# Expert tiles on ScalarE's queue, awaited weight pieces, later second copies of z, an own last buffer, and the closing norms in two halves

## The chip, the core and the metric

The kernel runs on one core of a Trainium2 chip. The core has five engines that run their own instruction streams and meet only at semaphores: TensorE (PE; its weight loads are shown apart as PEld), VectorE (DVE), ScalarE (ACT), GpSimd (POOL) and SyncE (SP, which here only issues DMAs). Sixteen DMA engines carry what SP, ACT and POOL issue. The metric is the device time of one launch in microseconds, median of three runs.

## What is computed

A cross-attention layer and a mixture of eight experts, in float32, on 32 x 128 = 4096 tokens of width 256. Cut to what matters:

```python
x = x + attention(layernorm(x), ctx) @ Wo + bo           # 16 heads of 64, context 32 x 128 x 192
z = layernorm(x)
top2_vals, top2_idx = top_k(z @ Wg + bg, 2)              # 8 experts, two per token
scores = softmax(top2_vals)
h = gelu(z @ W1[e] + b1[e])                              # 256 -> 1024, exact gelu
y = h @ W2[e] + b2[e]                                    # 1024 -> 256
out = x + layer_norm(z + sum_of_two(scores * y), gamma, beta)
```

## The kernel before, in words

The tokens go through two programs, one after the other, with a barrier of all engines between them.

**Attention** (`attention`) takes the tokens in eight groups `g` of 512 (NG = 8, GB = 4 tiles of 128) and each group in eight steps `m` of two heads. The order is written out by hand, engine by engine, in a function `turn(g)` of each; turns 0, 1 and the last are straight code, those between are a loop. A group's second norm, z, and its routing (logits, the two best experts, the place of each token's row in its experts' regions) are made one turn later. POOL scales the probabilities in every step (L566) and has extra work at fixed steps: at `NORM_STEP` 3 `normalise_out` writes z of the group before, two copies of each token (k = 0, 1: one row for each of its two experts; L523), and then `normalise_in` the next group's x; at step 4 it adds the bias to the residual; at step 5 it adds beta to x2; `SCATTER_STEPS` spread eight indirect DMAs (L559) that write the 2 x 512 rows of z to `routed_in`. PE transposes z at step 4 of the same turn (`transpose_routed`, L1025) and waits there for `z_ready`. `SPLIT_STEPS` spread over a turn the splitting of one expert's weights into a high and a low part, eight pieces of 512 columns (`split`, L547 and L549); SP stores each piece to `w_split` in DRAM (`store_piece`, L398). There are two piece buffers, so piece n waits until piece n-2 has been stored.

In the last turn SP issues the load of expert 0's weights (`Ring.load`, L182 to L187: two broadcasts of the biases and four loads of 1 MB) between two piece stores. After the last turn comes an epilogue for the last group: VectorE (L888) and POOL (L601) write its z into the same buffer z, so both wait for all the scatters of the group before; then logits, picks, `places` (L832), eight scatters, the tables of slots, and padding rows.

**Experts** (`experts`) runs 71 slots `s` (SLOTS) of 128 rows. Tables made on the chip give for each slot the row of its tile in `routed_in` (`x_row`), the expert's buffer and the count that the weights' semaphore must have reached (`need`). Two experts' weights fit (RING = 2): SP loads expert e as soon as the last slot of expert e-2 is done. PE's step `s`: transpose the tile of slot s+1 (`transpose_inputs`, L1367), output product of slot s-1, transpose the hidden tile of slot s, hidden product of slot s+1 (`hidden`), which waits for `need`. ACT makes high parts and gelu, VectorE the low parts, the bias and y (L1303).

POOL's step `s` in the experts, in this order on one queue:

```python
add_rows(s - 2, j)         # waits for y; indirect DMA adds y into sum_dram (L1178)
weigh_bias(s - 1, 1 - j)   # b2 * weight (L1186)
keep_meta(s, j)            # waits: pool.wait_ge(added, s * 16 - 16); copies weight and token out of the tile
load(s, j)                 # DMA of the tile of slot s + 2 into the same buffer (L1202)
```

So the tile of slot s+2 is asked for only after the add of slot s-2 has landed. The first two tiles are loaded by SP after the barrier (L1156).

The **tail** reads the sums back (eight DMAs of 512 KB, L1169) and norms them in four parts of two groups: VectorE the statistics and the reciprocal root (`scale`), ACT the normalising, gamma half by VectorE (L1342) and half by POOL (L1235), and POOL issues eight DMAs that add into `out` (L1231).

Of the kernel before, what the change touches and what calls it, by code (L numbers as in the profile page):

```python
# [18 lines left out]
F32 = mybir.dt.float32  # L19
# [8 lines left out]
P = 128  # L28
# [3 lines left out]
GB = 4  # L32
# [17 lines left out]
LOADED = 6 * 16  # L50
CONSTS = 10
TILE_BITS = 7
# [10 lines left out]
SPLIT_STEPS = {0: [0], 1: [1], 2: [2], 4: [3], 5: [4], 6: [5, 6], 7: [7]}  # L63
# [84 lines left out]
def build(nc, x, ctx_in, Wq, Wk, Wv, Wo, bo, Wg, bg, W1, b1, W2, b2, gamma, beta, out):  # L148
# [5 lines left out]
    with ExitStack() as whole:  # L154
        def keep(name, shape, dt):
# [4 lines left out]
        tables = Tables(keep)  # L160
        ring = Ring(nc, whole, keep, w_split, b1, b2)

        attention(nc, x, ctx_in, Wq, Wk, Wv, Wo, bo, Wg, bg, beta, flat, sum_dram, routed_in,
                  W1, W2, w_split, ident, cells, ring, tables)
        experts(nc, routed_in, ident, cells, ring, tables, sum_dram, gamma, flat)


class Ring:
# [9 lines left out]
    def load(self, eng, e):  # L178

        r = e % RING  # L180
        at = slice(r * WIDE, r * WIDE + WIDE)
# [3 lines left out]
        eng.dma_start(self.w1_lo[:, at].bitcast(F32), self.w_split[4 * e + 1]).then_inc(self.came, 16)  # L185
        eng.dma_start(self.w2_hi[:, at].bitcast(F32), self.w_split[4 * e + 2]).then_inc(self.came, 16)
        eng.dma_start(self.w2_lo[:, at].bitcast(F32), self.w_split[4 * e + 3]).then_inc(self.came, 16)  # L187
# [53 lines left out]
def attention(nc, x, ctx_in, Wq, Wk, Wv, Wo, bo, Wg, bg, beta, out, sum_dram, routed_in,  # L241
              W1, W2, w_split, ident, cells, weights, tables):
    with ExitStack() as ctx:
# [26 lines left out]
        xin, xn = sb("xin", [P, GB, D]), sb("xn", [P, GB, D])  # L270
# [60 lines left out]
        numbered = sem("numbered")  # L331
# [18 lines left out]
        def earlier(letter, m, by, end=""):  # L350

            return (f"{letter}{(m - by) % NM}{end}", 1 if m < by else 0)

# [8 lines left out]
        def _(sp):  # L362
# [16 lines left out]
            def store_z(g):  # L379
                row = g * GT if isinstance(g, int) else sp.snap(g * GT)  # L380
                sp.wait_ge(z_ready, g + 1)
                sp.dma_start(sum_dram[bass.ds(row, GT), :].rearrange("(b p) d -> p b d", p=P), z[:, :, 0, 0:D]).then_inc(z_stored, 16)
# [25 lines left out]
            def turn(g, more=True):  # L408
# [11 lines left out]
                if more:  # L420
                    next_x(g + 2 if isinstance(g, int) else sp.snap(g + 2))
                store_piece(g, 3)
                if not last:
                    load_w1(after)
                if not first:
                    store_x2(ago)
                store_piece(g, 4)
# [7 lines left out]
                store_piece(g, 5)  # L435
                store_piece(g, 6)
                store_piece(g, 7)
# [26 lines left out]
            for half in piece_stored:  # L464
                sp.wait_ge(half, NG * (PIECES // 2) * 32)

        @block.gpsimd
        def _(pool):
# [45 lines left out]
            def normalise_out(g):  # L514
# [6 lines left out]
                for k in range(2):  # L521
                    for b in range(GB):
                        last = pool.tensor_scalar(z[:, b, k, 0:D], x2[:, b, :], rstd[:, GB + b:GB + b + 1], shift[:, GB + b:GB + b + 1], ALU.mult, ALU.add)  # L523
                last.then_inc(z_ready, 1)
                number(g)

            def number(g):

                pool.tensor_copy(z[:, :, :, D + 1:D + 2].rearrange("p b k n -> p (b k) n"),
                                 ids[:, bass.ds(g, 1), :, :].rearrange("p g b k -> p (b k) g")).then_inc(numbered, 1)  # L530

            def add_beta(g):

                pool.wait_ge(z_ready, g + 1)
                pool.tensor_tensor(x2[:, :, :], x2[:, :, :], beta_all[:, :].unsqueeze(1).to_broadcast([P, GB, D]),
# [15 lines left out]
            def scatter(g, picks):  # L551
# [6 lines left out]
                for b, k in picks:  # L558
                    pool.indirect_dma_start(  # L559
                        out=routed_in, out_offset=bass.IndirectOffsetOnAxis(ap=places[:, b, k:k + 1], axis=0),  # L560
                        in_=z[:, b, k, :], in_offset=None).then_inc(scattered, 16)
# [7 lines left out]
            def turn(g):  # L569

                for m in range(NM):
# [5 lines left out]
                    if m == RESIDUAL_STEP and not is_first(g):  # L577
                        residual(g)
# [20 lines left out]
            pool.wait_ge(scattered, (16 * 2 * GB) * (NG - 1))  # L599
            for b in range(GB):  # L600
                pool.tensor_scalar(z[:, b, 1, 0:D], x2[:, b, :], rstd[:, GB + b:GB + b + 1], shift[:, GB + b:GB + b + 1], ALU.mult, ALU.add)  # L601
# [860 lines left out]
```

## Time and profile before

| what | value |
|---|---|
| median of 3 runs | 1288.81 us (1285.56 to 1290.82) |
| the profiled execution, its own time | 1290.24 us |
| its span, first to last instruction | 1287.1 us |
| PE busy | 1071.6 us, 83% |
| VectorE, ACT, POOL busy | 53%, 45%, 54% |
| mean granted TensorE clock | 0.932 |

The span is cut by the program into start (to about 60 us), attention (to about 655), the change of programs (PE runs again at 677.5), experts (to 1224.4) and tail. Busy shares say little across these; each part has its own limit. Times below are microseconds from the start of the span. PEclk is the granted TensorE clock as a share of its upper level, 2.4 GHz; 0.50 is the lower level, 1.2 GHz. An idle time in brackets names what released the engine.

### The profile page before, as it was taken

Reading aid. Unit: us, or ns where it says so; the run is one execution under the profiler, and the core shown is the slowest. Engines: PE = TensorE matmul, PEld = TensorE weight load, DVE = VectorE, ACT = ScalarE, POOL = GpSimd, SP = SyncE. Lnnn points to the kernel's source line nnn. Section 1 sums busy time; section 2 is a strip of 40 time slices with the busy share of each in tenths; the row PEclk is TensorE's granted clock in tenths of the full one; section 3 lists DMA queues with packets and bytes.
Section 4 is the critical chain, followed back from the end, with each engine's and each line's share of the span. In section 5 each row is a group of like instructions: output and inputs, shape, how many; then the busy total and the mean of one; then the engine's idle time right before and its main releaser. Section 6 shows DMA issues by size and latency. Waiting matters only on the chain. (4 is left out here: it accounts for less than half of the span.)

```text
span 1287.1 us, 27314 instructions
## 1 busy us (share of the span) xinstructions
PE 1071.6 (83%) x8003; PEld 935.0 (73%) x8004; DVE 680.3 (53%) x1604; ACT 576.5 (45%) x1346; POOL 689.3 (54%) x1011
## 2 busy tenths in 40 slices
PE   0899998998989899898518979979879979799900
PEld 0688787887878788787417969968769869689800
DVE  5465565765656576556534535535435435355563
ACT  1576565665657566565303323323223323234322
POOL 3445667667776766776533534534535444445423
PEclk9999999999999999999858989989889989899955
DMA  8133343444434243242635252255252343422256
GB/s 261 66 115 116 115 148 111 141 143 130 141 121 162 98 139 139 98 150 78 253 99 185 37 179 37 41 175 156 64 179 37 82 134 83 137 37 41 31 160 108
DMA packets 84632, 152.09 MB, mean 118 GB/s; under 512 B 12240, under 2 KB 53968, under 8 KB 80496
## 3 DMA queue, kind: packets, MB, share of 16 engines
q1 hardware_dynamic: 63632, 115.50, 25.6%
q0 software_dynamic: 17760, 31.08, 12.8%
q10 hardware_dynamic: 3200, 5.00, 1.3%
q8 instruction: 22, 0.36, 0.1%
q14 instruction: 18, 0.15, 0.0%
HBM read 86.33 MB, written 65.22 MB: 118 GB/s over the span
## 5 line engine op out<-in xcount | busy, mean ns | idle before, releaser
L566 POOL TENSOR_TENSOR probs<-probs,row_rec 128x512 f32<-128x512 f32 x128 | 132.9, 1041 | 148.3 <-DVE row_rec L777 148.2
L840 DVE TENSOR_REDUCE neg_max<-s_ps 128x4 f32<-128x512 f32 x128 | 82.5, 686 | 180.0 <-PE s_ps L960 179.8
L1356 PE MATMUL yo_ps<-w_hi,hT_hi 128*128 x568 | 170.6, 300 | 5.4 <-issue 4.2
L1257 ACT ACTIVATE hid<-hid 128x512 f32<-128x512 f32 x142 | 89.7, 632 | 170.3 <-DVE hid L1298 170.3
L655 ACT ACTIVATE probs<-s_ps,neg_max 128x128 f32<-128x128 f32 x512 | 147.3, 386 | 38.8 <-DVE neg_max L840 38.8
L1357 PE MATMUL yo_ps<-w_lo,hT_hi 128*128 x568 | 163.7, 288 | 0.0
L1358 PE MATMUL yo_ps<-w_hi,hT_lo 128*128 x568 | 163.5, 288 | 0.0
L193 POOL TENSOR_TENSOR cells<-cells 128x1 f32<-128x1 f32 x190 | 37.6, 198 | 200.8 <-DMA sum_dram<-y,token 147.3
L1252 ACT ACTIVATE hT_hi<-ht_ps 128x512 fp32r<-128x512 f32 x142 | 77.2, 596 | 147.8 <-PE ht_ps L1396 147.8
L1178 POOL DMA_INDIRECT sum_dram<-y,token x71 | 116.9, 1646 | 28.6 <-DVE y L1303 14.5
L1298 DVE TENSOR_TENSOR hid<-h_ps,b_all 128x512 f32<-128x512 f32 x142 | 98.2, 692 | 57.2 <-PE h_ps L1358 39.0
L1356 PE MATMUL h_ps<-w_hi,rT_hi 128*128 x284 | 119.2, 420 | 1.4 <-DVE rT_lo L1284 1.1
L1356 PEld LDWEIGHTS yo_ps<-w_hi,hT_hi 128*128 128x128 f32 x568 | 112.0, 197 | 10.0 <-issue 9.6
L1358 PE MATMUL h_ps<-w_hi,rT_lo 128*128 x284 | 113.1, 398 | 0.0
L1357 PE MATMUL h_ps<-w_lo,rT_hi 128*128 x284 | 112.6, 396 | 0.0
L1357 PEld LDWEIGHTS yo_ps<-w_lo,hT_hi 128*128 128x128 f32 x568 | 112.1, 197 | 0.0
L1358 PEld LDWEIGHTS yo_ps<-w_hi,hT_lo 128*128 128x128 f32 x568 | 111.5, 196 | 0.0
L1289 DVE TENSOR_TENSOR hT_lo<-ht_ps,hT_hi 128x512 fp32r<-128x512 f32 x142 | 91.5, 686 | 35.9 <-ACT hT_hi L1252 35.9
L776 DVE TENSOR_REDUCE row_sum<-probs 128x4 f32<-128x512 f32 x128 | 87.6, 685 | 37.8 <-ACT probs L655 35.3
L1202 POOL DMA_DIRECT2D tile<-routed_in x69 | 41.5, 601 | 93.7 <-issue 93.7
L1284 DVE TENSOR_TENSOR rT_lo<-rt_ps,rT_hi 128x256 fp32r<-128x256 f32 x71 | 30.2, 425 | 108.1 <-ACT rT_hi L1247 108.1
L1186 POOL TENSOR_TENSOR b2w<-b_all,weight 128x256 f32<-128x256 f32 x71 | 84.2, 1186 | 3.3 <-PE h_ps L1358 3.3
(178 smaller groups left out, 2772.3 us busy)
## 6 DMA issues: line engine op xcount, KB each, us to landing
stage<-in_L_ffn_W SPq DMA_DIRECT2D x16, 1024.0 KB, 6.6
w_split<-piece_hi SPq DMA_DIRECT2D x64, 256.0 KB, 2.2
w_split<-piece_lo SPq DMA_DIRECT2D x64, 256.0 KB, 2.4
w_hi<-w_split SPq DMA_DIRECT2D x16, 1024.0 KB, 9.5
w_lo<-w_split SPq DMA_DIRECT2D x16, 1024.0 KB, 11.9
tile<-routed_in POOLq DMA_DIRECT2D x69, 129.0 KB, 2.4
xin<-in_x SPq DMA_DIRECT2D x8, 512.0 KB, 3.6
x_bo<-in_x SPq DMA_DIRECT2D x8, 512.0 KB, 3.8
```

The lines of the kernel that those rows point to most:

```text
L566: pool.tensor_tensor(probs[:, m % 2, a, :, :], probs[:, m % 2, a, :, :], row_rec[:, a, :].unsqueeze(2).to_broadcast([P, GB, P]), ALU.mult) ...
L655: last = nc.scalar.activation(probs[:, m % 2, a, b, :], s_ps[:, a, b, :], ACT.Exp, bias=neg_max[:, a, b:b + 1])
L776: link(nc.vector.tensor_reduce(row_sum[:, a, :], probs[:, m % 2, a, :, :], AX_X, ALU.add))
L840: nc.vector.tensor_reduce(neg_max[:, a, :], s_ps[:, a, :, :], AX_X, ALU.max, negate=True).then_inc(maxed, 1)
L1178: pool.indirect_dma_start(out=sum_dram, out_offset=bass.IndirectOffsetOnAxis(ap=token[:, j:j + 1], axis=0), in_=y[:, j, :], in_offset=None ...
L1186: pool.tensor_tensor(b2w[:, j, :], b2_all[:, bass.ds(at, D)], weight[:, j:j + 1].to_broadcast([P, D]), ALU.mult).then_inc(b2w_ready, 1)
L1257: nc.scalar.activation(hid[:, 512 * a:512 * a + 512], hid[:, 512 * a:512 * a + 512], ACT.Gelu).then_inc(h_ready, 1)
L1289: nc.vector.tensor_tensor(hT_lo[:, 4 * a:4 * a + 4, :], ht_ps[:, a, :, :], hT_hi[:, 4 * a:4 * a + 4, :].bitcast(F32), ALU.subtract).then_i ...
L1298: nc.vector.tensor_tensor(hid[:, 512 * a:512 * a + 512], h_ps[:, a, :], b1_all[:, bass.ds(ats[a], 512)], ALU.add).then_inc(h_biased, 1)
L1356: mm(out, a_hi, b_hi, start=start, stop=False)
L1357: mm(out, a_hi, b_lo, start=False, stop=False)
L1358: return mm(out, a_lo, b_hi, start=False, stop=stop)
```

## The change

It has five parts.

1. **Tiles by ScalarE.** `keep_meta` and `load` move from POOL to ACT: after the high part of the inputs of slot s+1 ACT copies weight and token of that slot into a table `meta` with a place for every slot, and at the end of its step issues the tile of slot s+3. POOL keeps the bias product and the adds; the token's number is copied there when the add before has landed. VectorE's output now waits itself for the add two slots back. The first two tiles are loaded by SP at the end of the attention program, after the last scatter.
2. **Weights in awaited pieces.** `Ring.load` issues the two broadcasts, waits for both, and then loads eight halves of 512 KB, each issued when the one before has landed. LOADED goes from 6 x 16 to 10 x 16.
3. **Second copies a step later.** `normalise_out` writes only the first copies and then signals `z_ready`; `second_rows` writes the other four at step 4. The pieces of the weights move a step later from piece 3 on, and SP's stores and loads with them; the load of expert 0 now stands behind piece 3.
4. **Own last buffer.** The last group's z goes to `z_last`, which lies over `xin` and `xn`, so VectorE and POOL no longer wait for the scatters of the group before. `places` still does.
5. **Tail.** Two halves of four groups instead of four parts of two; gamma by VectorE alone.

```diff
-LOADED = 6 * 16
+LOADED = 10 * 16
+TAIL = NG // 2 * GB
...
-SPLIT_STEPS = {0: [0], 1: [1], 2: [2], 4: [3], 5: [4], 6: [5, 6], 7: [7]}
+SPLIT_STEPS = {0: [0], 1: [1], 2: [2], 5: [3], 6: [4, 5], 7: [6, 7]}
...
-        eng.dma_start(self.w1_hi[:, at].bitcast(F32), self.w_split[4 * e + 0]).then_inc(self.came, 16)
...
+        done += 32
+        for n, to in enumerate((self.w1_hi, self.w1_lo, self.w2_hi, self.w2_lo)):
+            for half in range(2):
+                eng.wait_ge(self.came, done)
+                cols = slice(half * (WIDE // 2), half * (WIDE // 2) + WIDE // 2)
+                at = slice(r * WIDE + cols.start, r * WIDE + cols.stop)
+                eng.dma_start(to[:, at].bitcast(F32), self.w_split[4 * e + n, :, cols]).then_inc(self.came, 16)
+                done += 16
...
+            sp.wait_ge(tables_ready, 1)
+            sp.wait_ge(scattered, 16 * 2 * GB * NG)
+            for s in range(2):
+                row = sp.value_load(tables.x_row[0:1, bass.ds(s, 1)], min_val=0, max_val=E * REGION)
+                sp.dma_start(tile[:, s, :], routed_in[bass.ds(row, P), :]).then_inc(tile_in[s], 16)
...
-                for k in range(2):
-                    for b in range(GB):
-                        last = pool.tensor_scalar(z[:, b, k, 0:D], x2[:, b, :], ...)
+                for b in range(GB):
+                    last = pool.tensor_scalar(z[:, b, 0, 0:D], x2[:, b, :], ...)
                 last.then_inc(z_ready, 1)
...
-            dve.wait_ge(z_stored, 16 * (NG - 1))
-            dve.wait_ge(scattered, (16 * 2 * GB) * (NG - 1))
             for b in range(GB):
-                last = nc.vector.tensor_scalar(z[:, b, 0, 0:D], ...)
+                last = nc.vector.tensor_scalar(z_last[:, b, 0, 0:D], ...)
...
+            def keep_meta(s, j):
+                nc.scalar.activation(meta[:, bass.ds(s, 1), :].rearrange("p s n -> p (s n)"), tile[:, j, D:D + 2], ACT.Identity).then_inc(meta_ready, 1)
+            def load(s, j):
+                row = from_table(act, tables.x_row, s + 2 if isinstance(s, int) else act.snap(s + 2), E * REGION)
+                act.wait_ge(meta_ready, s + 1)
+                act.dma_start(tile[:, j, :], routed_in[bass.ds(row, P), :]).then_inc(tile_in[j], 16)
+            def step(s, j, more=True):
+                after = s + 1 if isinstance(s, int) else act.snap(s + 1)
+                gelu(s)
+                high_inputs(after)
+                keep_meta(after, 1 - j)
+                high_hidden(s)
+                if more:
+                    load(after, 1 - j)
...
             def outputs(s, j):
+                if not (isinstance(s, int) and s < 2):
+                    dve.wait_ge(added, s * 16 - 16)
                 dve.wait_ge(b2w_ready, s + 1)
...
-            for i in range(NG // 2):
-                scale(i)
-                if i:
-                    finish(i - 1)
-            finish(NG // 2 - 1)
+            scale(0)
+            scale(1)
+            for g in range(NG):
+                finish(g)
```

How the instructions stand, at three places. **SP in the last turn of the attention**, from the store of piece 3 or 4 to the last piece store (L398 before, L412 in the change: two rows for each piece); before:

```order
L377 DMA out<-x 128x4x256
L398 DMA w_split<-piece_hi 128x512
L398 DMA w_split<-piece_lo 128x512
L182 DMA b_all<-in_L_ffn_b 128x1024
L183 DMA b_all<-in_L_ffn_b 128x256
L184 DMA w_hi<-w_split 128x2048
L185 DMA w_lo<-w_split 128x2048
L186 DMA w_hi<-w_split 128x2048
L187 DMA w_lo<-w_split 128x2048
L398 DMA w_split<-piece_hi 128x512
```

The same place in the change:

```order
L391 DMA out<-x 128x4x256
L412 DMA w_split<-piece_hi 128x512
L412 DMA w_split<-piece_lo 128x512
L185 DMA b_all<-in_L_ffn_b 128x1024
L186 DMA b_all<-in_L_ffn_b 128x256
L193 DMA w_hi<-w_split 128x1024 x2
L193 DMA w_lo<-w_split 128x1024 x2
L193 DMA w_hi<-w_split 128x1024 x2
L193 DMA w_lo<-w_split 128x1024 x2
L412 DMA w_split<-piece_hi 128x512
```

Before, piece 4 was stored ahead of the load and three pieces stood behind it; now four stand behind it, and the load waits between its own DMAs.

**POOL at the end of the last turn** (steps 6 and 7) and in the epilogue; L588 is the scaling of the probabilities, L569 and L571 a split piece, L581 the scatters, L545 the second copies, here of the change:

```order
L588 TENSOR_TENSOR probs<-probs,row_rec 128x512 x2
L581 DMA routed_in<-z,places 33920x258 x2
L569 TENSOR_SCALAR piece_hi<-stage 128x512
L571 TENSOR_TENSOR piece_lo<-stage,piece_hi 128x512
L569 TENSOR_SCALAR piece_hi<-stage 128x512
L571 TENSOR_TENSOR piece_lo<-stage,piece_hi 128x512
L581 DMA routed_in<-z,places 33920x258 x6
L545 TENSOR_SCALAR tokens<-x,rstd,shift 128x256 x4
L550 COPY tokens<-ids 128x8
L557 TENSOR_TENSOR x<-x,beta_all 128x1024
L581 DMA routed_in<-tokens,places 33920x258 x8
```

Before, one piece stood between the first two scatters and the other six; now there are two, pieces 6 and 7.

**ACT in the loop of the experts**, one step, in the change (gelu, high inputs, the copy to `meta`, high hidden, the row from the table, the tile's DMA); before, the step ended with the two high parts of the hidden tile:

```order
L1248 ACTIVATE hid<-hid 128x512
L1247 REGISTER_ALU
L1248 ACTIVATE hid<-hid 128x512
L1237 REGISTER_ALU
L1238 ACTIVATE rT_hi<-rt_ps 128x256
L1252 ISA
L1252 ACTIVATE meta<-tile 128x2
L1243 ACTIVATE hT_hi<-ht_ps 128x512 x2
...
L1161 TENSOR_LOAD x_row
L1161 ISA x2
L1258 ISA
L1258 DMA tile<-routed_in 128x258
```

The copy and the DMA are new on this queue; both stood on POOL's.

## Rows read from the trace of the kernel before

**Rows 1.** Window, experts: us, busy PE PEld DVE ACT POOL, PEclk, DMA, GB/s.

```profile
677.40:1224.40 547.00, 498.14 (x3266) 448.14 (x3266) 254.24 (x426) 188.19 (x356) 246.46 (x484) 0.95 0.38 96
```

**Rows 2.** Waits: who waited for whom, us in total, times, longest.

```profile
PE rt_ps L1367 <- DMA tile<-routed_in: 63.5, 7, 23.2
...
PE ring L1025 <- POOL z L523: 23.8, 7, 3.5
```

**Rows 3.** The outputs' line: count, duration in ns, first and last start.

```profile
L1303 DVE SCALAR_TENSOR_TENSOR y<-yo_ps,weight,b2w x71: 483/484/485, 692.6 to 1223.9; 128x256 f32<-128x256 f32 x71
```

**Rows 4.** Timeline of POOL while expert 2's weights load: start, us, operation, idle before.

```profile
751.63 0.19 POOL L193 TENSOR_TENSOR cells<-cells 128x1 f32<-128x1 f32 x1 [8.50 <-DMA sum_dram<-y,token]
...
753.39 0.60 POOL L1202 DMA_DIRECT2D tile<-routed_in  x1 [1.33 <-issue]
```

**Rows 5.** Timeline of POOL at z, then windows of two turns and one stretch.

```profile
439.01 4.31 POOL L523 TENSOR_SCALAR z<-x,rstd,shift 128x256 f32<-128x256 f32 x8
...
220.22:293.70 73.48, 69.56 (x593) 59.09 (x593) 46.31 (x124) 45.77 (x119) 52.68 (x67) 1.00 0.41 136
293.70:368.52 74.82, 71.06 (x592) 60.62 (x593) 46.26 (x124) 45.86 (x119) 52.60 (x67) 0.98 0.40 133
443.81:447.22 3.41, 3.41 (x18) 3.41 (x17) 0.00 (x0) 1.19 (x2) 3.41 (x6) 0.50 0.49 157
```

**Rows 6.** Timeline and chain, from expert 0's load to the first expert tile.

```profile
612.21 0.34 SPq L182 DMA_DIRECT2D b_all<-in_L_ffn_b  x1
...
631.14 0.62 POOL L547 TENSOR_SCALAR piece_hi<-stage 128x512 fp32r<-128x512 f32 x1 [3.86 <-DMA w_split<-piece_lo]
...
631.84 1.26 POOL L549 TENSOR_TENSOR piece_lo<-stage,piece_hi 128x512 fp32r<-128x512 f32 x1
...
642.36 2.04 DVE L888 TENSOR_SCALAR z<-x,rstd,shift 128x256 f32<-128x256 f32 x4 [6.14 <-DMA routed_in<-z,places]
...
655.78 1.04 POOL L559 DMA_INDIRECT routed_in<-z,places  x1 [8.38 <-DVE places L832]
...
674.47 0.28 SPq L1146
...
677.48 0.69 PE L1367 MATMUL rt_ps<-ident,tile 128*128 128x128 f32 x2 [23.16 <-DMA tile<-routed_in]
```

**Rows 7.** DMAs of the page (median landing), and landing of the tail's tile `sum_all`.

```profile
b_all<-in_L_ffn_b SPq DMA_DIRECT2D x8, 128.0 KB, 5.5
...
DMA to landing us min/median/max: 3.3/7.2/10.2
```

**Rows 8.** Timeline of SP: the first DMA of the loads of experts 3, 4 and 5.

```profile
837.70 0.33 SPq L182 DMA_DIRECT2D b_all<-in_L_ffn_b  x1
...
888.30 0.33 SPq L182 DMA_DIRECT2D b_all<-in_L_ffn_b  x1
...
937.36 0.33 SPq L182 DMA_DIRECT2D b_all<-in_L_ffn_b  x1
```

**Rows 9.** Timeline of the tail, and a window of its stores.

```profile
1233.53 2.71 DVE L1330 BATCH_NORM_STATS2 stats<-sum_all 128x6 f32<-128x256 f32 x8 [9.18 <-DMA sum_all<-sum_dram]
...
1239.58 2.71 DVE L1330 BATCH_NORM_STATS2 stats<-sum_all 128x6 f32<-128x256 f32 x8
...
1249.29 1.84 POOL L1231 DMA_DIRECT2D out<-sum_all  x2 [3.19 <-DVE sum_all L1342]
...
1250.60:1280.40 29.80, 0.00 (x0) 0.00 (x0) 16.48 (x57) 9.29 (x19) 12.79 (x10) 0.50 0.82 140
```

**Rows 10.** Timeline of one undisturbed step of the experts.

```profile
716.24 0.38 PE L1367 MATMUL rt_ps<-ident,tile 128*128 128x128 f32 x2
...
719.91 1.09 ACT L1252 ACTIVATE hT_hi<-ht_ps 128x512 fp32r<-128x512 f32 x2 [1.73 <-PE ht_ps L1396]
...
721.97 0.69 DVE L1298 TENSOR_TENSOR hid<-h_ps,b_all 128x512 f32<-128x512 f32 x1
...
729.70 0.38 PE L1367 MATMUL rt_ps<-ident,tile 128*128 128x128 f32 x2
```

More of the change, by code:

```diff
@@ L160, in build @@
         tables = Tables(keep)
+        tile = keep("tile", [P, 2, ROW], F32)
+        tile_in = [whole.enter_context(nc.semaphore(f"tile{j}_in")) for j in range(2)]
         ring = Ring(nc, whole, keep, w_split, b1, b2)
         attention(nc, x, ctx_in, Wq, Wk, Wv, Wo, bo, Wg, bg, beta, flat, sum_dram, routed_in,
-                  W1, W2, w_split, ident, cells, ring, tables)
-        experts(nc, routed_in, ident, cells, ring, tables, sum_dram, gamma, flat)
+                  W1, W2, w_split, ident, cells, ring, tables, tile, tile_in)
+        experts(nc, routed_in, ident, cells, ring, tables, tile, tile_in, sum_dram, gamma, flat)
 class Ring:
@@ L241, in attention @@
 def attention(nc, x, ctx_in, Wq, Wk, Wv, Wo, bo, Wg, bg, beta, out, sum_dram, routed_in,
[L242 removed]
+              W1, W2, w_split, ident, cells, weights, tables, tile, tile_in):
     with ExitStack() as ctx:
@@ L421, in turn @@
                     next_x(g + 2 if isinstance(g, int) else sp.snap(g + 2))
+                if not first:
+                    store_x2(ago)
                 store_piece(g, 3)
@@ L434, in turn @@
                     weights.load(sp, 0)
-                store_piece(g, 5)
-                store_piece(g, 6)
-                store_piece(g, 7)
+                for n in range(4, PIECES):
+                    store_piece(g, n)
                 if not last:
@@ L598, in _ @@
             pool.wait_ge(norm_ready, NG + 2)
[L599 to L603 removed]
+            second_rows(NG - 1)
             add_beta(NG - 1)
@@ L1021, in transpose_routed @@
                 pe.wait_ge(z_ready, g)
+                rows = z_last if isinstance(g, int) and g == NG else z
                 for k in range(KD):
@@ L1097, with experts @@
 LINKS_PER_GROUP = 47
-def experts(nc, routed_in, ident, cells, weights, tables, sum_dram, gamma, out):
+def experts(nc, routed_in, ident, cells, weights, tables, tile, tile_in, sum_dram, gamma, out):
     with ExitStack() as ctx:
@@ L1153, in _ @@
         def _(sp):
-            for s in range(2):
-                row = from_table(sp, tables.x_row, s, E * REGION)
-                sp.dma_start(tile[:, s, :], routed_in[bass.ds(row, P), :]).then_inc(first_in[s], 16)
             for e in range(1, E):
@@ L1218, in _ @@
+                add_rows(s, j)
+            weigh_bias(0, 0)
             step(0, 0)
-            step(1, 1)
-            step(2, 0)
-            with pool.Fori(1, SLOTS // 2 - 1) as i:
+            with pool.Fori(0, SLOTS // 2 - 1) as i:
                 step(pool.snap(i * 2 + 1), 1)
                 step(pool.snap(i * 2 + 2), 0)
-            for s in range(SLOTS - 2, SLOTS + 2):
-                if s == SLOTS + 1:
-                    pool.wait_ge(added, 16 * SLOTS - 16)
-                step(s, s % 2)
@@ L1428, in _ @@
             step(0, 0)
-            step(1, 1)
-            step(2, 0)
-            with pe.Fori(1, SLOTS // 2 - 1) as i:
+            with pe.Fori(0, SLOTS // 2 - 1) as i:
                 step(pe.snap(i * 2 + 1), 1)
```

171 lines of the change are left out of this document (78 added, 93 removed).

## The prediction

> **What bounds the kernel.** The windows come first: PE is busy for 498.1 of the experts' 547 us [rows 1] and for 69.6 of 73.5 in a turn of the attention [rows 5]. It bounds both, so what can be won is PE's own waits. The list of waits has two large ones [rows 2]: 63.5 us for the tiles of the experts, 23.2 of them the one wait between the two programs, and 23.8 us in seven equal waits for z.
>
> The 71 outputs run from 692.6 to 1223.9 [rows 3]: 531.3 us in 70 intervals. An undisturbed step takes (729.70 - 716.24) / 2 = 6.73 us [rows 10], 70 of them 471. So some 60 us are lost; the last two intervals have less work than a step, hence I take 61. POOL's timeline shows how: while the weights load, the add into `sum_dram` does not land, POOL waits 8.50 us for it, and the tile's DMA stands behind that wait [rows 4]. Of the seven waits of [rows 2] one is that between the programs; so it happens six times, at the loads of experts 2 to 7.
>
> **1. Tiles.** On ACT's queue the tile no longer stands behind an add. ACT ends its step's last operation at 719.91 + 1.09 = 721.0; the table's row and the issue cost POOL 1.33 us before its DMA [rows 4], so I put the tile of two steps on at 722.3, against 729.70 when PE wants it: 7.4 us. ACT has nothing due before the next bias ends at 721.97 + 0.69 = 722.66 [rows 10], so the new work fits ahead of the next gelu. If it ran later by some tenths, PE has the output product of a whole slot to run before it transposes what gelu made; I cost it at nothing, and if that cover were gone each tenth would be 7 us over 71 slots. The wait of VectorE for the add two slots back has two steps, 13.5 us; POOL's wait of 8.50 us is inside. **-61 us**; at least 40.3 (the 63.5 less the wait between the programs) as PE's waits alone, the rest being what follows each.
>
> **2. Pieces in the experts.** What does one awaited half megabyte cost? Nearest is the first load of the tail, 512 KB in the same shape with nothing in flight: 3.3 us [rows 7]. I take 3.4 with SP's wake-up; the other end is the 5.5 of the small broadcast, which stands behind another DMA and in the burst of weights [rows 7]. Nothing of its own queue stands ahead of a piece, so 3.3 is nearer, and for the range I go to the middle, 4.4. The broadcasts take those 5.5, counted from the second issue, 0.4 later: 5.9 + 8 x 3.4 = 33.1 us. The room: a load starts when expert e-2's last output is done, and PE asks for the weights one step before expert e-1's last output, so it has that expert's slots less one. The two shortest stretches between loads are 888.30 - 837.70 = 50.6 us and then 49.1 [rows 8]; less the 9 or 10 us lost in each that is six slots, so five steps, 33.7 us. 33.1 just fits; with five tiles and five adds crossing I expect 0.7 us twice: **+1.4** (0 to +15 at 4.4).
>
> The Trainium skill speaks against such waits ("DMA: Bandwidth & Descriptors", Rules for kernel authors: issue a DMA early and wait late, so that the fixed cost overlaps; Anatomy of one DMA puts that cost at about 2.0 us). By it the eight waits of a load expose 16 us that the four loads in a row did not, and an estimate from its figures is 2.0 + 0.5 MB at 436 GB/s = 3.2 us a piece, where the row has 3.3; the sum would be 2 to 3 us lower by it.
>
> **3. Second copies.** z is 4.31 us for eight operations [rows 5], and PE waits 3.5 us for the last of them [rows 2]. With the signal after four, 2.15 us less, seven times: -15.1. The wait also costs speed: in a stretch after z the granted clock is 0.50, the lower level of 1.2 GHz, for 3.41 us; the turn whose window shows 1.00 throughout took 73.48 us, the next, at 0.98, 74.82 [rows 5]. So a drop costs 1.34 us. Six of the seven waits have such a stretch behind them (one stands in the rows). I take it that a wait of 1.3 us brings none: -8.0 (0 if it does). The moved copies (2.15 us) and the piece that goes to step 7 (about 2 us [rows 6]) fall where POOL waits for VectorE in most steps; the one step that would start 2 us later is the first of a turn, and a step is 73.48 / 8 = 9.2 us long, in which PE has scores and projections to do before it wants those probabilities. If that cover were gone it would cost 2 us a turn, 14. **-23.1** (-15 to -23).
>
> **4. End of the attention.** This is the step that can turn. Expert 0's load is issued at 612.21 [rows 6], and SP is now held in it: eighth piece issued at 612.2 + 5.9 + 7 x 3.4 = 641.9, and only then the stores of pieces 4 to 7. Piece 6 on POOL waits for the store of piece 4, two DMAs of half a piece's size: about 645.5 (an estimate, 3.3 and 0.3 for the issue). Before, POOL was through piece 7 at 633.1 and had waited 3.86 us there [rows 6]. Then on POOL: two pieces of 0.62 + 1.26 us, six scatters of 1.04 and the gap of an issue, 1.3, and, as estimates from z's 4.31 for eight copies, 2.4 for four copies with the numbers and 2.4 for beta (both were done before while `places` was being made): the last eight scatters start at about 661.9 instead of 655.78 [rows 6], **+6.1**. The own last buffer gives VectorE its 6.14 us [rows 6] and they are lost again, since `places` waits for the scatters behind piece 7. If the load did not hold them, the start would be 6.1 us earlier; the two ends are -6.1 and +6.1 + 7 x 1.0 = +13.1 at 4.4 us a piece. The first tiles now fly during the end of POOL's program: PE started 3.0 us after SP could issue them [rows 6], 0.4 of which stay: **-2.6**. Together **+3.5**.
>
> **5. Tail.** The chain of statistics and root for eight rows took 1239.58 - 1233.53 = 6.05 us; its 2.71 of statistics and some 0.7 of their sums double, 9.5. The first store now stands behind two such chains and gamma, about 1.3 (0.69 for 512 columns [rows 10], here 1024): 1233.5 + 19 + 1.3 = 1253.8 instead of 1249.29 [rows 9], 4.5 late. But the stores kept the DMA engines busy for 0.82 of their 29.8 us; queued without gaps they need 24.4, 5.4 less. **-1** (-4 to +3).
>
> Sum: -61 + 1.4 - 23.1 + 3.5 - 1 = -80.2. The profiled execution took 1290.24, its span 1287.1; 1290.2 - 80.2 = 1210. It stands 1.4 over the median, so the forecast is **1208.5 us** (own range 1203 to 1215). About 0.5%, 6 us, can be told from no change here.
>
> **Rivals.**
> - *Expert 0's load holds nothing.* The +6.1 becomes -6.1: 1196.5. For it: before, the same pieces waited too and were through by 633.1. Against: it needs piece 4's store some 9 us sooner, pieces of 2.1 us. Chance 0.08.
> - *The clock falls all the same* after the shorter z waits: +8, 1216.5. For it: seven waits, six drops, so the rows do not show where the edge is. 0.12.
> - *A piece costs 4.4 us* beside tiles, adds and stores: +7 at the end of the attention, (5.9 + 35.2 - 33.7) x 2 - 1.4 = +13.4 in the two short experts: 1229. 0.11.
> - *Tiles are late anyway.* POOL waited 8.50 us for an add in the burst of weights, and the add had been issued some 2 us sooner; a tile that flew as long, 10.5 us, would be 3.1 late, and with the (61 - 40.3) / 6 = 3.4 that follows each wait now 6.5, six times: 1247.5. Against: a wait now stands between half megabytes. The skill's sentence for it is in the same page, "Issuing engines are not separate DMA queues": a DMA from another engine saves issue time alone, all run on the same 16 engines. By that the move to ACT alone would leave the tiles in the burst; that POOL's wait and not the flight was the long part [rows 4] speaks for the move. 0.05.
> - *Slower than before*: a piece costs over twice its lone time. At 6.9 us it is 3.5 x 7 = 24.5 at the end of the attention and (5.9 + 55.2 - 33.7) x 2 = 54.8 in the two short experts, 79 in all, and the gain is eaten; it decides from there, and at 7.5 us the sum is 28.7 + 64.4 = 93 and the time 1301. Against: 3.3 alone, and one transfer of the tail that waited behind seven others took 10.2 in all [rows 7]. 0.02.
>
> The forecast has the other 0.62. **Range 1196 to 1226**: it takes in the first two rivals and the third up to 4.2 us a piece, and leaves out some 0.15. Faster 0.96, same 0.02, slower 0.02.
>
> **What would show it.** Right: no wait of PE for tiles inside the experts, outputs 6.73 us apart but for two short waits for weights; waits for z of about 1.3 us at full clock; SP's eight issues 3.4 us apart; POOL held at piece 6 of the last turn until about the eighth; first store later, last store earlier. Wrong: tile waits over 3 us at the loads, PE waiting for weights at more than two experts, steps over 6.8 us with ACT or VectorE named, turns still at 74.8 us, or the experts starting earlier than the attention's gain alone explains.

## The result and the profile after

The changed kernel takes 1209.78 us, median of four runs (1207.55 to 1210.67), beside 1289.82 for the kernel before in the same session: a ratio of 0.937, 95% interval 0.9321 to 0.9418. The profiled execution took 1210.67, its span is 1208.9, where that of before was 1287.1: 78.2 us less.

Where they went, by marks that both traces have: PE's first product of the attention, PE coming to the last group's z (616.74 less a wait of 7.46 in the change, 644.45 less 14.50 before), the first expert tile, the first and the last output, the end. Each row is the stretch up to its mark, in us:

| up to | before | after | difference | predicted |
|---|---|---|---|---|
| first product | 37.5 | 38.2 | +0.7 | none |
| the last group's z | 592.5 | 571.1 | -21.4 | -23.1 |
| first expert tile | 47.5 | 51.3 | +3.8 | +3.5 |
| first output | 15.1 | 16.0 | +0.9 | none |
| last output | 531.2 | 474.0 | -57.2 | -59.6 |
| the end | 63.3 | 58.3 | -5.0 | -1 |

The stretch of the experts and the outputs' line first (window: us, busy PE PEld DVE ACT POOL, PEclk, DMA, GB/s):

```profile
660.50:1151.10 490.60, 482.90 (x3266) 437.68 (x3266) 254.27 (x427) 194.00 (x427) 190.19 (x348) 0.99 0.43 107
```

```profile
L1318 DVE SCALAR_TENSOR_TENSOR y<-yo_ps,meta,b2w x71: 482/484/485, 676.5 to 1150.6; 128x256 f32<-128x256 f32 x71
```

Against [rows 1] PE is busy for 482.9 of 490.6 us, where it was 498.1 of 547: most of the idle time is gone, and PE's busy time itself is 15 us less, at a granted clock of 0.99 instead of 0.95. That clock belongs to the late tiles as well: PE had stood idle for 5.9 to 7.4 us, and behind each of the six late tiles the first 3 us of products ran at the lower level. One of these stretches, behind the late tile in the load of expert 3, and then the whole stretch from the first to the last output, before and in the change:

```profile
854.46:857.46 3.00, 2.64 (x11) 2.25 (x12) 0.42 (x1) 0.38 (x1) 1.03 (x4) 0.50 0.01 1
692.62:1223.87 531.25, 485.25 (x3203) 437.66 (x3201) 248.43 (x416) 182.38 (x346) 244.10 (x477) 0.96 0.36 89
676.55:1150.59 474.04, 469.55 (x3203) 426.98 (x3201) 248.30 (x417) 188.01 (x414) 188.64 (x344) 1.00 0.43 105
```

Of the 57.2 us won here, 41.5 were idle time of PE and 15.7 its busy time. No wait for a tile is left inside the experts. The list of waits has these lines where [rows 2] had 63.5 and 23.8:

```profile
POOL cells L200 <- DMA sum_dram<-y,token: 92.8, 65, 3.3
POOL piece_hi L569 <- DMA w_split<-piece_lo: 20.2, 1, 20.2
DVE places L851 <- DMA routed_in<-z,places: 12.0, 1, 12.0
DVE y L1318 <- DMA sum_dram<-y,token: 11.3, 9, 2.9
PE ring L1043 <- POOL z L539: 9.0, 7, 1.4
```

PE waits 1.4 us at most for z, seven times; VectorE's output now waits itself for an add in 9 of 71 cases, 2.9 us at most. Windows of two turns of the loop, and of six turns from 144.05 on:

```profile
215.82:287.52 71.70, 69.83 (x592) 59.13 (x593) 46.51 (x126) 45.74 (x120) 52.70 (x67) 1.00 0.42 140
287.52:358.99 71.47, 69.77 (x592) 59.10 (x592) 46.45 (x125) 45.75 (x120) 52.65 (x67) 1.00 0.41 140
144.05:573.14 429.09, 418.65 (x3552) 354.63 (x3552) 276.56 (x736) 274.63 (x716) 314.78 (x387) 1.00 0.40 137
```

Where [rows 5] had 73.48 and 74.82 there is 71.5, at the upper level of the clock throughout: none of the six drops is left.

The end of the attention, timelines of SP and POOL (start, us, operation, idle before):

```profile
591.51 0.34 SPq L185 DMA_DIRECT2D b_all<-in_L_ffn_b  x1
...
617.02 3.89 SPq L193 DMA_DIRECT2D w_lo<-w_split  x2
620.96 0.43 SPq L412 DMA_DIRECT2D w_split<-piece_hi  x1
...
655.57 1.48 SPq L482 DMA_DIRECT2D tile<-routed_in  x2
```

```profile
605.62 0.97 POOL L581 DMA_INDIRECT routed_in<-z,places  x1 [0.30 <-issue]
626.76 0.62 POOL L569 TENSOR_SCALAR piece_hi<-stage 128x512 fp32r<-128x512 f32 x1 [20.18 <-DMA w_split<-piece_lo]
...
643.16 1.04 POOL L581 DMA_INDIRECT routed_in<-tokens,places  x1 [0.15 <-issue]
```

SP issues the eighth half megabyte at 617.02 + 3.89 - 0.33 = 620.6, 29.1 us after the load began, and the store of piece 4 right behind it. POOL, free at 606.6, stands 20.18 us for that store. Everything after it on POOL is late: the last eight scatters start 51.65 us after the load began, before 655.78 - 612.21 = 43.57 [rows 6].

PE's two waits for weights and the outputs beside them:

```profile
846.66 0.50 PE L1369 MATMUL h_ps<-w_hi,rT_hi 128*128 x1 [0.94 <-DMA w_lo<-w_split]
...
845.08 0.48 DVE L1318 SCALAR_TENSOR_TENSOR y<-yo_ps,meta,b2w 128x256 f32<-128x256 f32 x1 [1.03 <-PE yo_ps L1371]
853.98 0.48 DVE L1318 SCALAR_TENSOR_TENSOR y<-yo_ps,meta,b2w 128x256 f32<-128x256 f32 x1 [2.01 <-PE yo_ps L1371]
```

A wait of 0.94 us makes the interval between two outputs 8.90 us, 2.2 more than the 6.74 that the others take on average (without the last two, which have less work); the second, at the other six-slot expert, the same (8.94). Of the other 68 intervals one is over 6.8 us (6.88), so VectorE's own waits for adds lengthen no step.

The tail, POOL's timeline and a window from the first store to the last landing:

```profile
1179.97 0.94 POOL L1227 DMA_DIRECT2D out<-sum_all  x1 [26.55 <-DVE sum_all L1356]
1181.10 0.88 POOL L1227 DMA_DIRECT2D out<-sum_all  x1 [0.19 <-issue]
...
1187.97 0.85 POOL L1227 DMA_DIRECT2D out<-sum_all  x1 [0.36 <-DVE sum_all L1356]
```

```profile
1180.00:1204.40 24.40, 0.00 (x0) 0.00 (x0) 7.68 (x7) 6.42 (x14) 6.87 (x8) 0.50 0.91 172
```

The first store leaves 29.4 us after the last output, before 1249.29 - 1223.87 = 25.4 [rows 3, 9]; but all eight are issued in 8 us and fly at 172 GB/s instead of 140 [rows 9], and the last lands at 1204.40, 53.8 us after the last output instead of 58.3.

### The profile page after: what moved, and what is told of

It is laid out like the page before. It is cut to its first block and busy times, and to the rows that moved or that the text cites. A ratio compares the mean times of both kernels' runs of the same rounds, so it can differ in the third digit from the quotient of the medians.

```text
span 1208.9 us, 27610 instructions
## 1 busy us (share of the span) xinstructions
PE 1049.0 (87%) x8003; PEld 915.8 (76%) x8004; DVE 676.7 (56%) x1582; ACT 581.7 (48%) x1417; POOL 623.5 (52%) x871
## 5 line engine op out<-in xcount | busy, mean ns | idle before, releaser
L588 POOL TENSOR_TENSOR probs<-probs,row_rec 128x512 f32<-128x512 f32 x128 | 132.6, 1043 | 128.5 <-DVE row_rec L796 128.5
L1369 PE MATMUL yo_ps<-w_hi,hT_hi 128*128 x568 | 165.1, 291 | 2.9 <-issue 1.7
L1371 PE MATMUL yo_ps<-w_hi,hT_lo 128*128 x568 | 159.5, 281 | 0.0
L1370 PE MATMUL yo_ps<-w_lo,hT_hi 128*128 x568 | 159.2, 280 | 0.0
L1197 POOL DMA_INDIRECT sum_dram<-y,token x71 | 113.2, 1594 | 40.0 <-issue 32.2
L1369 PEld LDWEIGHTS yo_ps<-w_hi,hT_hi 128*128 128x128 f32 x568 | 107.2, 189 | 3.8 <-issue 3.8
L1370 PEld LDWEIGHTS yo_ps<-w_lo,hT_hi 128*128 128x128 f32 x568 | 107.2, 189 | 0.0
L1371 PEld LDWEIGHTS yo_ps<-w_hi,hT_lo 128*128 128x128 f32 x568 | 106.9, 188 | 0.0
L666 ACT ACTIVATE kT<-ring 128x512 f32<-128x512 f32 x64 | 38.2, 597 | 104.6 <-PE ring L967 104.6
L571 POOL TENSOR_TENSOR piece_lo<-stage,piece_hi 128x512 fp32r<-128x512 f32 x64 | 82.5, 1289 | 5.3
L1208 POOL TENSOR_TENSOR b2w<-b_all,meta 128x256 f32 (+1 forms) x71 | 43.4, 611 | 72.7 <-PE h_ps L1371 72.7
```

The costliest lines, as they stand in the source:

```text
L571: pool.tensor_tensor(piece_lo[:, n % 2, :], src, piece_hi[:, n % 2, :].bitcast(F32), ALU.subtract).then_inc(piece_ready, 1)
L588: pool.tensor_tensor(probs[:, m % 2, a, :, :], probs[:, m % 2, a, :, :], row_rec[:, a, :].unsqueeze(2).to_broadcast([P, GB, P]), ALU.mult) ...
L1197: pool.indirect_dma_start(out=sum_dram, out_offset=bass.IndirectOffsetOnAxis(ap=token[:, j:j + 1], axis=0), in_=y[:, j, :], in_offset=None ...
L1369: mm(out, a_hi, b_hi, start=start, stop=False)
L1370: mm(out, a_hi, b_lo, start=False, stop=False)
L1371: return mm(out, a_lo, b_hi, start=False, stop=stop)
```

## The experiments

Ten kernels; each was timed beside the kernel before. "After" is the changed kernel, 1209.8.

### Which of the two edits freed the tiles?

`e1_act_only` is after with the loads of experts 1 to 7 in a row; `e2_pieces_only` is before with awaited pieces there.

```diff
 e1:
-                eng.wait_ge(self.came, done)
+                if e == 0:
+                    eng.wait_ge(self.came, done)
 e2, in the kernel before (with LOADED = 10 * 16 and the eight halves of the change):
+                if e > 0:
+                    eng.wait_ge(self.came, done)
```

> The changed kernel, but the loads of experts 1 to 7 issue their eight halves in a row, with no wait between them (expert 0's load as in the change). My theory: what held the tiles was the add in front of them on POOL's queue, in the burst of weights; with the tile on ACT's queue 7.4 us ahead of its need, the awaited pieces guard against a burst of some 8 x 2.5 = 20 us, in which a tile flies up to the 10.5 us of the old add. Then each of six loads makes PE wait 3.1 us or more for a tile, with what follows 6.5; the two short waits for weights (4.3 us in all) go: 1209.8 - 4.3 + 6 x 6.5 = 1244.5, or 1224 if the flight is no longer and nothing follows. Rival A, the queue alone was the cause: tiles fly in 2 to 5 us also between weights in a row, no wait for tiles, 1205.5. Rival B: VectorE's new wait for the add two slots back becomes the one that holds, seen as a wait of the output line at each load.

> The kernel before, with the awaited pieces in the loads of experts 1 to 7 alone (expert 0's eight halves in a row, tiles still on POOL's queue behind the adds). My theory: the burst is the cause of POOL's 8.50 us, so it falls to the 3 to 4 us of one piece beside the add; but a tile there leaves POOL only 3.4 us before PE wants it, of which the flight takes 2.1, so adds that meet a piece still make tiles 1 to 2 us late in some of the five steps of each load: the tile waits inside the experts fall from 40 to between 10 and 20 us, and the time to 1289.8 - 61 + 4.3 + 20 to 30, 1253 to 1263. Rival A, the burst alone was the cause and POOL's order harmless: no tile waits, 1233. Rival B, POOL's order is the cause: 33 us of traffic instead of some 20 hold more adds, and the time stays above 1275.

Measured: e1 1207.06 us (ratio to before 0.9337, 0.9315 to 0.9358), e2 1251.99 (0.9674, 0.964 to 0.9707). The outputs' lines, e1 then e2 (first and last start behind the durations):

```profile
L1319 DVE SCALAR_TENSOR_TENSOR y<-yo_ps,meta,b2w x71: 483/484/486, 677.4 to 1147.8; 128x256 f32<-128x256 f32 x71
```

```profile
L1308 DVE SCALAR_TENSOR_TENSOR y<-yo_ps,weight,b2w x71: 483/484/484, 695.3 to 1186.4; 128x256 f32<-128x256 f32 x71
```

From first to last output: 531.2 us with neither edit, 491.1 with pieces alone, 470.4 with ScalarE alone, 474.0 with both. **My theory for e1 fell.** Its rival A held in the time and in that PE waits for no tile, but not in the flights, which it put at 2 to 5 us; of rival B there is one wait of 1.1 us. In e1 adds wait in the burst as before (POOL up to 7.6 us), and a tile flies up to 8.1 us, but nobody stands behind the add, and the tile is asked for early enough: ScalarE's timeline, and PE's at the step that wants this tile, while expert 2's weights load:

```profile
726.09 0.35 ACTq L1259 DMA_DIRECT2D tile<-routed_in  x1
```

```profile
734.69 0.38 PE L1378 MATMUL rt_ps<-ident,tile 128*128 128x128 f32 x2
```

8.6 us of lead (the prediction had 7.4) against the longest flight of the run, 8.1, which is this tile's:

```profile
DMA to landing us min/median/max: 2.0/2.1/8.1
```

Two steps of 70 are 0.3 us long, the two waits for weights are gone, and 3.6 us are won. So the pieces are not needed for the tiles, and cost what they cost. Alone they are worth 40.1 us, since the add behind which the tile stands then waits at most 2.9 us:

```profile
POOL cells L198 <- DMA sum_dram<-y,token: 121.4, 66, 2.9
PE rt_ps L1372 <- DMA tile<-routed_in: 24.6, 6, 22.0
```

The time is 1 us under what I expected of e2 (1253 to 1263), but not by the waits that I named: PE's tile waits inside the experts are 2.6 us in this line, while 22 of 70 intervals are 6.95 us or longer. From first to last output e2 has these windows and waits:

```profile
695.28:1186.40 491.12, 476.90 (x3203) 427.56 (x3201) 248.46 (x416) 181.88 (x346) 244.44 (x477) 1.00 0.42 102
PE yo_ps L1361 <- issue: 10.0, 17, 0.9
```

The clock stays up behind tile waits of 0.7 us at most, so the drops are gone in e2 too. Of the 20.7 us that e2 needs more than e1, 12.8 are idle time of PE and 8.0 busy time at the same clock. Most of the idle time stands ahead of output products and has no releaser in the trace; what makes it is not shown.

### What holds the end of the attention?

`e3_free0` issues expert 0's eight halves in a row; `e7_shared_z` is after with the last z in the shared buffer again.

```diff
 e3:
-                eng.wait_ge(self.came, done)
+                if e > 0:
+                    eng.wait_ge(self.came, done)
 e7:
+            dve.wait_ge(z_stored, 16 * (NG - 1))
+            dve.wait_ge(scattered, (16 * 2 * GB) * (NG - 1))
-                last = nc.vector.tensor_scalar(z_last[:, b, 0, 0:D], ...)
+                last = nc.vector.tensor_scalar(z[:, b, 0, 0:D], ...)
```

> The changed kernel, but expert 0's eight halves are issued in a row, with no wait between them (the other experts as in the change). My theory: what makes the end of the attention late is SP held inside this load, so piece 6 of the last turn on POOL, which waited 20.2 us, waits under 5; the last eight scatters then start when the places are there, and not behind POOL's pieces: some 12 us sooner (643.2 before this edit), 1209.8 - 12 = 1198; and the own last buffer gets its 6 us back. Rival: the four megabytes in a row are in the way of the stores of x2 and of pieces 4 and 5 behind them on the same 16 DMA engines, the wait at piece 6 stays over 12 us, and the gain is under 5: 1205 to 1210.

> The changed kernel, but the last group's z goes into the shared buffer again, so VectorE and POOL wait there for all scatters of the group before. My theory: in the change these scatters land at 639.6, held by SP in expert 0's load, and the chain from z to the places takes 615.3 to 627.7 = 12.4 us when nothing holds it; with the shared buffer it all stands behind the scatters: +12, 1222, with VectorE waiting some 24 us for the scatters ahead of z and PE as long for z. Rival, my prediction's sentence (what the own buffer gives is lost again at the places, so it is worth nothing): 1210.

Measured: e3 1197.84 us (0.9265, 0.9238 to 0.9291), as the theory had it; e7 1220.33 (0.9446, 0.9424 to 0.9469), near the theory's 1222. POOL in e3:

```profile
610.74 0.62 POOL L570 TENSOR_SCALAR piece_hi<-stage 128x512 fp32r<-128x512 f32 x1 [2.40 <-DMA w_split<-piece_lo]
...
632.46 1.03 POOL L582 DMA_INDIRECT routed_in<-tokens,places  x1 [4.66 <-DVE places L852]
```

The wait of 20.18 us is 2.40, POOL now waits for the places instead of the reverse, and the scatters start 10.7 us sooner. The attention itself ran 1.8 us later in this execution; counted from PE's coming to the last z, the first tile is 11.4 us sooner. The experts are 2.9 us shorter as well (471.1) and the tail 1.8, for which no experiment was made. In e7 VectorE stands 25.54 us ahead of z:

```profile
640.63 2.04 DVE L908 TENSOR_SCALAR z<-x,rstd,shift 128x256 f32<-128x256 f32 x4 [25.54 <-DMA routed_in<-z,places]
```

and the first output comes at 689.00 instead of 676.55, 12.4 us later. So the own buffer is worth 12.4 us at the start of the experts, of which 10.6 are left in the whole time: without it the end of the attention would have been 16 us longer than before, and not 3.8.

### How far apart must pieces be?

`e4_two` keeps two halves in flight in every load.

```diff
+            if n % 2 or n == 0:
+                eng.wait_ge(self.came, done + 32 + 16 * (n // 2))
+            if n and (n % 2 == 0 or n == 7):
+                eng.wait_ge(self.side, 64 * e + 16 * ((n + 1) // 2))
+            eng.dma_start(to[:, at].bitcast(F32), ...).then_inc(self.came if n % 2 else self.side, 16)
```

> The changed kernel, but every load keeps two halves in flight: each is issued when the one two before it has landed, on two semaphores. My theory: a piece of 3.4 us is a fixed part and some 2.5 us of transfer (the tail's stores of the same size, queued, are 2.48 us apart), so a load takes 5.9 + 8 x 2.5 to 2.7 = 26 to 27.5 us instead of 34.7, the two waits of PE for weights go (-4.3), and at the end of the attention SP is out of expert 0's load some 6 us sooner, so the experts start up to 6 us sooner: 1209.8 - 4.3 - 6 = 1199.5, with tiles still in time (flights up to 4.5 + 2.5 = 7.0 us, against 7.4). Rival: two in flight share the engines so that each takes twice as long and nothing is saved, 1210; or tiles, now behind up to a megabyte, come late by 1 to 3 us at several loads, which eats the 4.3: 1204 to 1215.

Measured: 1199.46 us (0.9272, 0.9247 to 0.9296), the theory's time, with less of it at the end of the attention than expected. No interval between outputs is over 6.95 us, they take 469.7 in all (673.1 to 1142.8), piece 6 waits 14.6 us instead of 20.2 and the first tile is 3.2 us sooner, or 4.9 counted from PE's coming to the last z (6 expected); the longest flight of a tile is 5.3 us.

### z, and the clock behind it

```diff
-                for b in range(GB):
-                    last = pool.tensor_scalar(z[:, b, 0, 0:D], x2[:, b, :], ...)
+                for k in range(2):
+                    for b in range(GB):
+                        last = pool.tensor_scalar(z[:, b, k, 0:D], x2[:, b, :], ...)
                 last.then_inc(z_ready, 1)
```

> The changed kernel, but z is signalled after all eight copies again, which then stand together at step 3 as before (nothing is left of them at step 4). My theory: each of the seven waits of PE for z is 2.0 to 2.15 us longer (14 to 15 us), and the drops of the clock to 0.50 come back behind six of them at 1.34 us each (8.0): turns alternate between 73.5 and 74.8 us instead of 71.5, and the time is 1209.8 + 22 to 23 = 1232. Rival A: the clock stays up, since something else in the turn was moved too (the pieces): +14 to 15, 1224.5. Rival B: the copies at step 4 cost part of it back, so undoing them gains that: under +12, 1221 or less.

Measured: 1236.35 us (0.957, 0.9554 to 0.9587), 26.6 over after. Waits, then windows of two turns and of one stretch behind z, of this kernel:

```profile
PE ring L1044 <- POOL z L540: 24.0, 7, 3.5
```

```profile
222.73:296.31 73.58, 69.62 (x593) 59.13 (x593) 46.52 (x124) 45.86 (x119) 52.60 (x67) 1.00 0.41 136
296.31:371.08 74.77, 70.99 (x593) 60.56 (x593) 46.45 (x124) 45.97 (x119) 52.55 (x67) 0.98 0.39 133
296.01:299.43 3.42, 3.12 (x15) 3.12 (x16) 0.00 (x0) 1.19 (x2) 3.42 (x7) 0.50 0.44 153
```

The waits are 24.0 instead of 9.0 us, and six stretches of 3.41 us at the lower level stand behind them again. Expert 0's load is issued 615.09 - 591.51 = 23.6 us later, 1.6 of it a later start of PE in this execution: 22.0 us for z, the theory's value. The other 4.6 us are that start and about 1 us each at the end of the attention, in the experts and in the tail, with no cause that the rows show.

### The tail

`e6_four_parts` is after with the tail of before.

```diff
-            scale(0)
-            scale(1)
-            for g in range(NG):
-                finish(g)
+            for i in range(NG // 2):
+                scale(i)
+                if i:
+                    finish(i - 1)
+            finish(NG // 2 - 1)
```

> The changed kernel with the tail of before (four parts of two groups, half of gamma by POOL between its own stores, two transfers to a semaphore). The trace of the change has the tail 5.0 us shorter, where the prediction had 1. My theory now: all of it is the tail's own, as the eight stores leave no gaps (2.48 us apart) while POOL's gamma held them before: +4.5 to 5.0, 1214.5, first store 4 us sooner after the last output and the last landing 4.5 later. Rival, the term as predicted: +1, 1210.8, and the rest of the 5.0 came with the state of DMA and POOL at the end of the experts.

Measured: 1216.06 us (0.9418, 0.94 to 0.9436), 6.3 over after; in the trace the tail is 62.4 us, 4.1 more. The theory's size holds within 0.4 us, the rival's (+1) does not. POOL's timeline:

```profile
1176.45 1.86 POOL L1227 DMA_DIRECT2D out<-sum_all  x2 [3.18 <-DVE sum_all L1363]
1179.05 2.33 POOL L1232 TENSOR_TENSOR sum_all<-sum_all,gamma_all 128x1024 f32<-128x1024 f32 x1 [0.74 <-ACT sum_all L1293]
1185.39 1.78 POOL L1227 DMA_DIRECT2D out<-sum_all  x2 [4.00 <-DVE sum_all L1363]
```

A pair of stores leaves 8.9 us after the one before, when VectorE is through a part, and the pair before has landed by then (within 7.9 us): nothing flies while the next is issued (only the fourth pair leaves while the third still flies). So for these pairs it is VectorE, for which POOL waits 4.00 us, that makes the gaps, and not POOL's own gamma as my theory had it. Which of the two edits, halves or gamma, won how much was not tested apart.

### Versions that beat both

`e8_best` joins expert 0's load in a row, two halves in flight for the others, and in the tail gamma for groups 0 to 2 between the second half's statistics. `e9_no_pieces` is after without any wait between pieces. `e10_drain` is e8 without POOL's wait for the last scatters.

```diff
 e8, beside the loads of e3 and e4:
+                    if i and n < NG // 2 - 1:
+                        finish(n)
 e9:
-                eng.wait_ge(self.came, done)
 e10:
             scatter(NG - 1, [(b, k) for b in range(GB) for k in range(2)])
-            pool.wait_ge(scattered, 16 * 2 * GB * NG)
```

> A version from what the first four runs showed: expert 0's eight halves in a row, two halves in flight in the loads of experts 1 to 7, and in the tail VectorE multiplies groups 0 to 2 by gamma between the statistics of the second half, so that the first store leaves some 7 us sooner. Theory: the experts start as in the run with expert 0's load free (667.5 for the first output), take 469.7 to 471 us, and the last store lands 5 us sooner after the last output, since the stores, 2.48 us apart, start sooner and only the fourth meets a gap: 1197.8 - 1.5 - 5 = 1191. Rival: the stores that start sooner fly beside nothing that was free, or the statistics wait for them, and the tail gains nothing: 1196.

> The changed kernel without any awaited piece: the eight halves of every expert's load, expert 0's too, are issued in a row; the other four parts of the change stand. Theory from the first two calls (the awaits are worth nothing here: tiles asked for by ScalarE 7.4 us ahead bear flights of 7 to 8 us in the burst, and SP held in expert 0's load costs 12): the two savings add up, 1207.1 - 12.0 = 1195, first output near 667.5, experts 470.4 us long with at most two steps of 7.1, no wait for weights. Rival, the awaits have a use that shows only when both loads are free (expert 1's load meets the first tiles and adds in the burst): tile waits of 2 us or more after the barrier, 1200.

> The best version so far (expert 0's load free, two halves in flight, gamma between the statistics), without the wait of POOL for the last scatters at the end of the attention program; SP still waits for them ahead of the first tiles. In the trace POOL saw the last scatter land and then took 5.3 us for the end of its program, the last thing that the experts waited for. Theory: the end of POOL's program needs no landing, so it starts at POOL's last issue, some 2.4 us sooner, and the experts start that much sooner: 1192.1 - 2.4 = 1189.7. Rival: the end itself lasts until POOL's own DMAs have landed (5.3 us becomes 7.7): 1192.

Measured: e8 1192.13 us (0.9224, 0.9206 to 0.9242), e9 1194.85 (0.9244, 0.922 to 0.9268), e10 1191.24 (0.9217, 0.9196 to 0.9237). e8 and e9 are within 1.2 us of their theories; e9, the change with its awaits taken out, is 15 us faster than the change itself. In e8 the tail is 54.9 us, 3.4 less than in after (of the 5 expected), since the fourth store waits longer than I thought:

```profile
1164.00 0.84 POOL L1231 DMA_DIRECT2D out<-sum_all  x1 [1.57 <-DVE sum_all L1362]
1170.50 0.85 POOL L1231 DMA_DIRECT2D out<-sum_all  x1 [5.65 <-DVE sum_all L1362]
```

For e10 the time decides nothing: 0.9 us less is within the intervals. The trace does: from POOL's last scatter to PE's first tile it is 646.91 - 640.33 = 6.6 us, in e8 650.42 - 642.01 = 8.4: 1.8 us less, where the theory had 2.4 and its rival none. Rows of e10:

```profile
640.33 0.97 POOL L585 DMA_INDIRECT routed_in<-tokens,places  x1 [0.31 <-issue]
```

```profile
646.91 0.66 PE L1382 MATMUL rt_ps<-ident,tile 128*128 128x128 f32 x2 [17.33 <-PEq L254]
```

## Why the prediction came out as it did

The time, 1209.8, is 1.3 from the forecast; in the span it is 78.2 us of the 80.2 of the sum. That it comes so close is partly luck. The tail gave 4.0 us more than its term; against that tiles and pieces together gave 2.4 less, the second copies 1.7 and the end of the attention 0.3 less, and 1.6 us were in no term.

1. **Tiles, -61**: e1, which has this part without the awaits of experts 1 to 7, has the outputs 60.8 us closer together than before. The size was right; the lead is 8.6 us where I had 7.4. What I had left as "what follows each" of the waits is in part the clock, which had fallen behind each late tile (0.50 in the window from 854.46). Against the rival of late tiles I argued with the waits between half megabytes; that reason falls with e1, as tiles bear the whole burst, by half a microsecond. The Trainium skill's sentence ("DMA: Bandwidth & Descriptors", Issuing engines are not separate DMA queues) holds in its first half: the tile shares the engines with the weights, and its flight grows from 2.1 to 8.1 us. That another issuing engine saves issue time alone does not hold here, and the measurement decides: the issue itself had stood 8.50 us behind another transfer's landing [rows 4].
2. **Pieces, +1.4**: the mechanism was right (two stalls, at the two six-slot experts, and no others), the size not: 474.0 - 470.4 = +3.6. The load took some 34.7 us where I had 33.1 (the broadcasts 4.4 instead of 5.9, a piece 3.8 instead of 3.4), and each stall cost 2.2 us where PE waits 0.94: I priced the wait and not what comes behind it. The Trainium skill's rule that spoke against these waits ("DMA: Bandwidth & Descriptors", Rules for kernel authors: issue early, wait late) was weighed as 2 to 3 us of the sum. The 2.0 us used for that stand there for a DMA that GpSimd issues; these are SP's. e9 shows what the awaits were worth here: all together they cost 1209.8 - 1194.9 = 14.9 us. By e3 some 12 of these are the hold of SP at the end of the attention, which is no fixed cost of a DMA but what was queued behind the load.
3. **Second copies, -23.1**: -21.4 by the marks, 22.0 by undoing it. The waits went from 23.8 to 9.0 us (14.8, predicted 15.1), and all six drops vanished, which settles the rival on the clock; but the turns of 71.5 us are 0.1 longer than 73.48 less the shorter wait, which the moved copies may cost (not tested apart).
4. **End of the attention, +3.5**: +3.8, but as +8.1 and -4.3 where I had +6.1 and -2.6. The cause was the one named (e3 takes the hold away and 12 us of the time with it), and the eighth half was issued 29.1 us after the load began, predicted 29.7; piece 4's stores took about 5 us instead of 3.3. Against that the last scatters landed 1.4 us sooner after their start, and the tiles loaded early gave 2.9. That the own buffer's gain is lost at the places is right as a sum against before; read as a worth, it is wrong, as e7 shows. The rival "the load holds nothing" did not come about in the change; its 12 us are real and are left lying there.
5. **Tail, -1**: -5.0. The term was mis-sized. I took the stores' need from the share of busy DMA, 0.82 of 29.8 us [rows 9], as 5.4 us to win. Issued without gaps the eight do go from first issue to last landing in 24.4 us; but what they had taken was 32.9, and the window of 29.8 leaves out its ends: 8.4 won, against 4.0 of a later first store; 0.5 more lies behind the last landing.

Start (+0.7) and the first step of the experts (+0.9) were in no term.

## What to carry to other kernels

When a DMA is late, look first at what stands ahead of it in its engine's order: here a tile behind another transfer's landing cost 61 us, and moving its issue to an engine with nothing to wait for won all of it, while smoothing the traffic won 40 alone and cost 4 on top of the move. An awaited load holds every later DMA of its engine, so before breaking one up, list what is queued behind it and who waits for that; and price a stall by the interval between outputs, not by the wait on its row.

## What the runs showed of the hardware

- Four megabytes in a row on SP delay a tile of 129 KB issued by ScalarE from 2.1 us (median) to 8.1 at most; with half megabytes awaited to 4.5, with two in flight to 5.3.
- The stores into `out` that add, 512 KB each, issued without gaps land 2.48 us apart in the change (1191.97 to 1204.40 for the last six), with 172 GB/s in the window 1180.00:1204.40; in pairs with gaps, before, it is 128 GB/s from first issue to last landing (1249.30:1282.20).
- The instruction that ends POOL's program takes 5.3 us in the traces of before, after and e8 (SP's 0.1 in the last two), and PE's first expert tile follows it within 0.3 us in after and e8. In e10, where POOL does not wait for its scatters, it ends 5.3 us after the last issue (641.30 to 646.6); the scatters landed at 642.9, so the 5.3 us do not start with the landing.
- Six waits of PE of 5.9 to 7.4 us for tiles, before, each had a clock of 0.50 behind them; in e2 tile waits of up to 0.7 us had none (1.00 from first to last output).
